# Softplus in another order: excess on GpSimd, logarithm with a bias, underflow test on VectorE

### What is the reference?

```python
def _rmsnorm(x, w):
    return x * jax.lax.rsqrt(jnp.mean(x * x, axis=-1, keepdims=True) + EPS) * w
...
delta = jax.nn.softplus(dt @ dt_proj_w + dt_proj_b)
y = _selective_scan(xr, delta, A, Bm, Cm, D)
```

### What was edited?

ScalarE's pass 1 + e is gone. VectorE forms w = (e + 1) - 1 in one operation; GpSimd subtracts w from e (the rounding error, now with the other sign, so that the rest adds it); ScalarE takes the logarithm of w + 1 by a bias and waits for GpSimd's subtraction. The test for underflow goes from three GpSimd operations to one VectorE operation against a bound formed once. The mean of squares gets its 1/D in ScalarE's square, and epsilon on VectorE.

```diff
-            def one_plus(j, c):
-                act.wait_ge(exp_done, 3 * j + c + 1)
...
-                nc.scalar.activation(du[:, j % NG, c, :], dl[:, j % NG, c, :], ACT.Identity,
-                                     bias=1.0).then_inc(u1_done, 1)
-
             def logarithm(j, c):
-                act.wait_ge(err_done, 3 * j + c + 1)
-                nc.scalar.activation(du[:, j % NG, c, :], du[:, j % NG, c, :], ACT.Ln).then_inc(ln_done, 1)
+                act.wait_ge(excess_done, 3 * j + c + 1)
+                nc.scalar.activation(du[:, j % NG, c, :], du[:, j % NG, c, :], ACT.Ln, bias=1.0).then_inc(ln_done, 1)
...
-                pe.wait_ge(below_ready, CI * (j + 1))
+                pe.wait_ge(below_ready, j + 1)
...
-            def scale_squares(j):
-                pool.wait_ge(ms_ready, 4 * j + 4)
-                t = slice(j % NG * SG, (j % NG + 1) * SG)
-                nc.gpsimd.tensor_scalar(ms[:, t], ms[:, t], 1.0 / D, EPS_RMS, ALU.mult, ALU.add).then_inc(ms_scaled, 1)
...
+            def excess(j, c):
+                pool.wait_ge(w_done, 3 * j + c + 1)
+                nc.gpsimd.tensor_tensor(dl[:, j % NG, c, :], dl[:, j % NG, c, :], du[:, j % NG, c, :],
+                                        ALU.subtract).then_inc(excess_done, 1)
+
             def rest(j, c):
-                pool.wait_ge(err_done, 3 * j + c + 1)
+                pool.wait_ge(excess_done, 3 * j + c + 1)
                 pool.wait_ge(relu_done, 3 * j + c + 1)
                 nc.gpsimd.tensor_tensor(relu_s[:, c, :], relu_s[:, c, :], dl[:, j % NG, c, :],
-                                        ALU.subtract).then_inc(rest_done, 1)
+                                        ALU.add).then_inc(rest_done, 1)
...
-            def weakest_below(j):
-                if j >= 2:
-                    pool.wait_ge(count_ready, j - 1)
-                for c in range(CI):
-                    pool.wait_ge(delta_ready, 3 * j + c + 1)
-                    nc.gpsimd.tensor_scalar(below[:, j % 2, c:c + 1], dmin[:, j % 2, c:c + 1],
-                                            weakest[:, j // NG, c:c + 1], UNDERFLOW, ALU.mult,
-                                            ALU.is_le).then_inc(below_ready, 1)
...
             for i in range(9):
                 if i - 2 in CHUNKS:
+                    excess(i - 2, 0)
+                    excess(i - 2, 1)
                     rest(i - 2, 0)
+                    excess(i - 2, 2)
                     rest(i - 2, 1)
                     rest(i - 2, 2)
                     step_times_input(i - 2, 0)
...
+            def raise_squares(j):
+                dve.wait_ge(ms_ready, 4 * j + 4)
+                t = slice(j % NG * SG, (j % NG + 1) * SG)
+                nc.vector.tensor_scalar(ms[:, t], ms[:, t], EPS_RMS, None, ALU.add).then_inc(ms_raised, 1)
...
-            def error(j, c):
+            def beyond_one(j, c):
                 g = j % NG
-                dve.wait_ge(u1_done, 3 * j + c + 1)
-                nc.vector.scalar_tensor_tensor(dl[:, g, c, :], du[:, g, c, :], 1.0, dl[:, g, c, :],
-                                               ALU.subtract, ALU.subtract).then_inc(err_done, 1)
+                dve.wait_ge(exp_done, 3 * j + c + 1)
+                if j >= NG:
+                    dve.wait_ge(t_ready, 3 * (j - NG) + c + 1)
+                nc.vector.tensor_scalar(du[:, g, c, :], dl[:, g, c, :], 1.0, 1.0, ALU.add, ALU.subtract).then_inc(w_done, 1)
...
+            def weakest_below(j):
+                dve.wait_ge(delta_ready, 3 * j + 3)
+                if j >= 2:
+                    dve.wait_ge(count_ready, j - 1)
+                nc.vector.tensor_tensor(below[:, j % 2, :], dmin[:, j % 2, :], enough[:, j // NG, :],
+                                        ALU.is_ge).then_inc(below_ready, 1)
```

More of the change, by code:

```diff
@@ L133, in build @@
         weakest = sb("weakest", [P, NL, CI])
+        enough = sb("enough", [P, NL, CI])
         below = sb("below", [P, 2, CI])
@@ L190, in build @@
         idf_ready, idx_ready = sem("idf_ready"), sem("idx_ready")
-        ms_ready, ms_scaled, rstd_ready, xs_ready = (sem(n) for n in ("ms_ready", "ms_scaled", "rstd_ready", "xs_ready"))
+        ms_ready, ms_raised, rstd_ready, xs_ready = (sem(n) for n in ("ms_ready", "ms_raised", "rstd_ready", "xs_ready"))
         tr_ready, xt_ready = sem("tr_ready"), sem("xt_ready")
@@ L196, in build @@
         xp_ready, dbl_ready, bc_ready = sem("xp_ready"), sem("dbl_ready"), sem("bc_ready")
-        s_ready, abs_done, relu_done, exp_done, u1_done, err_done, ln_done, rest_done, delta_ready, du_ready = (
-            sem(n) for n in ("s_ready", "abs_done", "relu_done", "exp_done", "u1_done", "err_done", "ln_done",
+        s_ready, abs_done, relu_done, exp_done, w_done, excess_done, ln_done, rest_done, delta_ready, du_ready = (
+            sem(n) for n in ("s_ready", "abs_done", "relu_done", "exp_done", "w_done", "excess_done", "ln_done",
                              "rest_done", "delta_ready", "du_ready"))
@@ L230, in build @@
         IN_LOADS, XP_LOADS, OUT_LOADS, LATE_LOADS = 16 * 6, 16 * 3, 16, 16 * 8
-        PREP = 5
+        PREP = 7
         def seqs(ap):
@@ L326, in exponential @@
                                      scale=-1.0).then_inc(exp_done, 1)
-            def one_plus(j, c):
-                act.wait_ge(exp_done, 3 * j + c + 1)
-                if j >= NG:
-                    act.wait_ge(t_ready, 3 * (j - NG) + c + 1)
-                nc.scalar.activation(du[:, j % NG, c, :], dl[:, j % NG, c, :], ACT.Identity,
-                                     bias=1.0).then_inc(u1_done, 1)
             def logarithm(j, c):
-                act.wait_ge(err_done, 3 * j + c + 1)
-                nc.scalar.activation(du[:, j % NG, c, :], du[:, j % NG, c, :], ACT.Ln).then_inc(ln_done, 1)
+                act.wait_ge(excess_done, 3 * j + c + 1)
+                nc.scalar.activation(du[:, j % NG, c, :], du[:, j % NG, c, :], ACT.Ln, bias=1.0).then_inc(ln_done, 1)
             def silu_input(j, c):
@@ L375, in square_sums @@
                     nc.scalar.activation(xsr[:, j % 2, i, :], h[:, t, :], ACT.Square,
-                                         accum_out=ms[:, t:t + 1]).then_inc(ms_ready, 1)
+                                         scale=D ** -0.5, accum_out=ms[:, t:t + 1]).then_inc(ms_ready, 1)
             def states_act(j):
@@ L400, in _ @@
                     positive_part(i - 4, 0)
-                    one_plus(i - 4, 0)
                     magnitude(i - 4, 1)
@@ L405, in _ @@
                     magnitude(i - 4, 2)
-                    one_plus(i - 4, 1)
                     exponential(i - 4, 2)
@@ L409, in _ @@
                     first_tap(i - 3, 0)
-                if i - 4 in CHUNKS:
-                    one_plus(i - 4, 2)
-                if i - 3 in CHUNKS:
                     first_tap(i - 3, 1)
@@ L1355, in _ @@
             gather(0)
-            def scale_squares(j):
-                pool.wait_ge(ms_ready, 4 * j + 4)
-                t = slice(j % NG * SG, (j % NG + 1) * SG)
-                nc.gpsimd.tensor_scalar(ms[:, t], ms[:, t], 1.0 / D, EPS_RMS, ALU.mult, ALU.add).then_inc(ms_scaled, 1)
             def root_inverse_in(j):
-                pool.wait_ge(ms_scaled, j + 1)
+                pool.wait_ge(ms_raised, j + 1)
                 t = slice(j % NG * SG, (j % NG + 1) * SG)
                 nc.gpsimd.tensor_tensor(rstd[:, t], ms[:, t], neg_half[:, t], ALU.pow).then_inc(rstd_ready, 1)
+            def excess(j, c):
+                pool.wait_ge(w_done, 3 * j + c + 1)
+                nc.gpsimd.tensor_tensor(dl[:, j % NG, c, :], dl[:, j % NG, c, :], du[:, j % NG, c, :],
+                                        ALU.subtract).then_inc(excess_done, 1)
             def rest(j, c):
-                pool.wait_ge(err_done, 3 * j + c + 1)
+                pool.wait_ge(excess_done, 3 * j + c + 1)
                 pool.wait_ge(relu_done, 3 * j + c + 1)
                 nc.gpsimd.tensor_tensor(relu_s[:, c, :], relu_s[:, c, :], dl[:, j % NG, c, :],
-                                        ALU.subtract).then_inc(rest_done, 1)
+                                        ALU.add).then_inc(rest_done, 1)
             def step_times_input(j, c):
@@ L1417, in _ @@
                 if i in CHUNKS:
-                    scale_squares(i)
                     root_inverse_in(i)
@@ L1430, in _ @@
                     add_first(i - 2, 0)
-                    weakest_below(i - 2)
                     add_first(i - 2, 1)
@@ L1500, in ones_columns @@
                 nc.gpsimd.memset(va[b][:, :, :, HD:HD + 1], 1.0).then_inc(ones_col, 1)
+            excess(7, 0)
+            excess(7, 1)
             rest(7, 0)
+            excess(7, 2)
             rest(7, 1)
@@ L1513, in _ @@
             add_first(7, 0)
-            weakest_below(7)
             root_inverse(1)
@@ L1667, in _ @@
             nc.vector.tensor_reduce(weakest[:, :, :], decay[:, :, :, 1:], AX_X, ALU.max).then_inc(prep, 1)
+            dve.wait_ge(prep, 5)
```

(20 more changed lines are left out.)

### What did one profiled run look like?

How to read it: one execution, slowest core, us unless ns; L and a number is a source line. 1 busy time by engine, 2 the same in 40 slices (tenths; PEclk the granted TensorE clock), 3 DMA queues, 4 the chain that set the end, 5 groups by cost and what they waited for, 6 DMA issues and landing times.

```text
span 408.2 us, 6860 instructions
## 1 busy us (share of the span) xinstructions
PE 363.5 (89%) x2012; PEld 202.1 (49%) x2012; DVE 325.3 (80%) x672; ACT 275.8 (68%) x510; POOL 274.1 (67%) x350
## 2 busy tenths in 40 slices
PE   0389798999999999999997999999999999999765
PEld 0324133246354453353532796684564664566554
DVE  2059899989899899998999988458687888779732
ACT  2267989989989988989978622443657575565541
POOL 5537547877798899897987975505546456748851
PEclk9999989699999999999999789999999999999999
DMA  6743000000000000000000000000000000000001
GB/s 152 212 139 68 8 0 0 1 2 1 0 2 2 0 2 1 1 2 0 2 1 1 2 0 2 0 2 2 1 2 12 11 21 1 21 10 19 24 15 36
DMA packets 7057, 7.92 MB, mean 19 GB/s; under 512 B 1615, under 2 KB 6056, under 8 KB 7017
## 3 DMA queue, kind: packets, MB, share of 16 engines
q1 hardware_dynamic: 5382, 5.71, 4.6%
q0 software_dynamic: 768, 1.57, 1.9%
q10 hardware_dynamic: 866, 0.17, 0.3%
HBM read 5.87 MB, written 1.57 MB: 18 GB/s over the span
## 4 chain that ended last, share of the span: by engine, by line
PE 57%; POOL 13%; ACT 11%; issue 10%; DVE 7%; DMA 1%; DVEq 0%; POOLq 0%; ACTq 0%
PE bank L679 7%; PE bank L653 5%; PE bank L829 5%; PE bank L728 4%; PE bank L889 4%; PE bank L920 3%; PE bank L683 3%; PE bank L933 3%; POOL pair L1391 2%; PE bank L970 2%; PE bank L955 2%; PE bank L743 2%; POOL arena L1397 2%; PE bank L892 2%; POOL du L1376 2%
## 5 line engine op out<-in xcount | busy, mean ns | idle before, releaser
L679 PE MATMUL bank<-ring,win 128*128 128x512 f32 x96 | 55.3, 664 | 6.2 <-DVE pair L1721 3.7
L1721 DVE SCALAR_TENSOR_TENSOR pair<-bank,cw,pair 128x508 f32<-128x508 f32 (+2 forms) x72 | 51.0, 731 | 10.1 <-ACT pair L307 8.6
L1370 POOL TENSOR_TENSOR arena<-arena,dl 128x512 f32<-128x512 f32 x24 | 41.3, 1728 | 14.2 <-DVE dl L1713 10.8
L653 PE MATMUL bank<-ident 128*128 128x128 f32 x266 | 40.5, 300 | 9.2 <-ACT arena L528 4.7
L653 PEld LDWEIGHTS bank<-ident 128*128 128x128 f32 x266 | 34.6, 204 | 25.5 <-issue 12.1
L1376 POOL TENSOR_TENSOR du<-dl,pair 128x512 f32<-128x512 f32 x24 | 30.6, 1275 | 23.8 <-DVE dmin L1730 23.8
L1397 POOL TENSOR_TENSOR arena<-arena 128x512 f32<-128x512 f32 x24 | 37.7, 1570 | 9.9 <-DVE arena L1757 9.4
L829 PE MATMUL bank<-wout,pair 128*128 128x192 f32 x192 | 35.4, 342 | 0.0
L829 PEld LDWEIGHTS bank<-wout,pair 128*128 128x128 f32 x192 | 32.8, 199 | 1.8 <-issue 1.8
L483 ACT ACTIVATE du<-bank 128x512 f32<-128x512 f32 x48 | 25.1, 598 | 10.5 <-PE bank L920 10.4
L679 PEld LDWEIGHTS bank<-ring,win 128*128 128x128 f32 x96 | 15.6, 198 | 33.3 <-issue 16.1
(11 more groups left out here) (174 smaller groups left out, 910.9 us busy)
## 6 DMA issues: line engine op xcount, KB each, us to landing
out<-h SPq DMA_DIRECT2D x16, 96.0 KB, 1.6
win<-in_w SPq DMA_DIRECT2D x2, 384.0 KB
arena<-ffn_in_t SPq DMA_DIRECT2D x1, 768.0 KB
wout<-out_w SPq DMA_DIRECT2D x2, 288.0 KB
win_rest<-in_w SPq DMA_DIRECT2D x2, 192.0 KB
arena<-ffn_out_t SPq DMA_DIRECT2D x1, 384.0 KB
wa<-w_qkv SPq DMA_DIRECT2D x1, 384.0 KB
h<-emb,idx POOLq DMA_INDIRECT x16, 6.1
```

Of the source, the lines that this page charges most:

```text
L653: nc.tensor.matmul(bank[:, b, 0:P], ident[:, :], ident[:, :], start=True, stop=True)
L679: nc.tensor.matmul(bank[:, IN_BANKS[m], :], win[:, j // NG, m * P:(m + 1) * P], xtr[:, j % 2, m % 2, :], start=True, stop=False)
L1370: nc.gpsimd.tensor_tensor(relu_s[:, c, :], relu_s[:, c, :], dl[:, j % NG, c, :], ALU.subtract).then_inc(rest_done, 1)
L1721: nc.vector.scalar_tensor_tensor(acc, seqs(bank[:, X_BANKS[c], :])[:, :, 0:LEN - tap], cw[:, j // NG, c, TAPS - 1 - tap:TAPS - tap], acc, ...
```

### How long did it take before?

| | before |
|---|---|
| time, median of 3 runs | 410.81 us (409.86 to 411.18) |
| profiled execution, its own time | 410.03 us |
| span of the profiled execution | 408.2 us |
| TensorE (PE) busy | 363.5 us, 89% |
| VectorE (DVE) busy | 325.3 us, 80% |
| ScalarE (ACT) busy | 275.8 us, 68% |
| GpSimd (POOL) busy | 274.1 us, 67% |

### What was predicted before the run?

TensorE was taken to be close to the limit in the eight chunks, capping the gain at about 0.9 us each. Net -0.3 us a chunk took 410.8 to 408.4, a little more in the first chunks to 408.0 us, range 403.5 to 413.0.

### What happened to the run time?

Run time went up by 2.8%.

The changed kernel took 422.92 us, median of 10 runs (421.32 to 429.68); the kernel before, in the same comparison, 410.87 us (10 runs). The ratio is 1.0278, with a 95% interval of 1.0239 to 1.0318: 2.8% slower, about 12 us. Some executions of a kernel run longer than the rest, at a lower mean granted clock; the medians include them, ratios and intervals leave them out. The span of the profiled execution is 421.8 us, against 408.2 us before.

What follows compares the result with a forecast made beforehand.

Steps and rivals of the forecast that it cites:

- TensorE bounds the chunks and waits for GpSimd's test; taking the test off can give up to 0.9 us a chunk: Tower chunks: TensorE is close to the limit, so a chunk can give back at most about 0.9 us, some 7 in eight.
- VectorE saves 1.5 us a chunk, for a pass of 475 ns replaces one of 974: Softplus on VectorE: a one-operand pass, priced at 475 ns from the feed-forward, replaces a two-operand 974 ns pass, saving 1.5 us.
- VectorE's two small operations cost about 0.2 us: VectorE in each chunk: its two tiny new operations add about 0.2 us.
- VectorE stalls about 2.3 us for the product, and the older wait of 0.9 us for the root goes: VectorE waits about 2.3 us at channel group 0's product; its 0.9 us wait for GpSimd's root falls away.
- The chain grows by one GpSimd pass and one more sum: Softplus chain: a subtraction and one more sum stand between VectorE's last pass and group 0's product, 2.6 us or more.
- Net about -0.3 us a chunk: Per chunk: the stall against VectorE's saving, the vanished root wait and GpSimd's earlier start nets about -0.3 us.
- an earlier start of GpSimd: GpSimd in each chunk: starting earlier was counted as a gain against VectorE's stall, with no size given.
- Eight equal chunks, the first a little better: Eight tower chunks at -0.3 us each give 408.4; the first chunks, with VectorE fuller, gain a little more: 408.0 us.
- The way to a slower end that the prediction named: GpSimd passes stretch, the stall passes 3 us, each chunk loses 0.4 us: 414 us; slower by over 0.3% had chance 0.28.

### Why was the prediction wrong?

Forecast: 408.0 us, range 403.5 to 413.0, faster at 0.50. Measured: 422.92 us.

The main cause of the slowdown is the one pass that the change puts on GpSimd inside softplus, the subtraction of w from e: with it alone left out (e itself was then added in place of the rounding error) the kernel took 401.87 us, 21.0 us less than the changed kernel and 9 us less than the kernel before. It acts in more than one way. As a wait: with its result not awaited by the logarithm, and the product moved ahead of two sums in GpSimd's queue, but the pass itself still there, the kernel took 415.22 us, 7.7 us less than the changed one. The other 13.3 us remained with the pass on GpSimd: VectorE's same work is stretched from 23.8 to about 25.3 us a chunk beside it, and later GpSimd passes come late. How these 13.3 us divide, no run separates. Part of the 21.0 us shows as slower TensorE work: in the profiled executions TensorE was busy 371.3 us with the subtraction and 358.5 us without it, for the same 2012 instructions, at a mean granted clock of 0.95 and 0.98. Whether the waits bring the lower clock on was not tested.

Step by step (the scan layers run as eight chunks; a chunk's time is read between two of the flags that VectorE raises, one a chunk):

- *TensorE bounds the chunks and waits for GpSimd's test; taking the test off can give up to 0.9 us a chunk.* Right, and a little more: with softplus as before and the test on VectorE a chunk fell from 26.76 to 25.6 us, TensorE busy without a gap, and the kernel took 407.38 us against 411.15 us for the kernel before in that comparison.
- *VectorE saves 1.5 us a chunk, for a pass of 475 ns replaces one of 974.* This is the step that failed. The new pass took 804 ns, the old one 907 in the same stretch, and VectorE's sum that forms the step size rose from 852 to 981 ns. VectorE's busy time in a regular chunk did not fall: 25.60 us before and 25.66 after. The price was taken from the feed-forward, where GpSimd was busy 105.24 of 183 us; in the chunks it was busy 96.15 of 112 us, from 88 to 200 us. With the subtraction left out the same two passes took 490 and 708 ns, so it is the added GpSimd pass that takes the saving away. The Trainium skill, "SBUF — State Buffer", section "SBUF: two separate sides", says that one pair of ports is held by either a GpSimd operation or a VectorE operation in a two-port mode (or a VectorE operation with two inputs in SBUF, beside a GpSimd operation that reads SBUF), that the one which starts first holds it for its whole length, and that the other blocks. The trace agrees in kind: the pass begun at 128.01 us, beside a GpSimd sum from 127.81 to 129.09, ended at 129.37 and took 1.36 us; the shortest of these passes took 0.41 us. As it ended 0.28 us behind the sum, less than those 0.41 us, a part of it ran beside the sum, if the ends in the trace are exact.
- *VectorE's two small operations cost about 0.2 us.* They measured 0.80 and 0.25 us, together 1.05 us a chunk. No row that the prediction names stood behind the 0.2.
- *VectorE stalls about 2.3 us for the product, and the older wait of 0.9 us for the root goes.* Right in kind: it waited 1.4 to 1.8 us for GpSimd's product of step and input, and the wait for GpSimd's inverse root of the norm was gone.
- *The chain grows by one GpSimd pass and one more sum.* Incomplete. ScalarE's logarithm waits for the subtraction as well (1.70 us), and through ScalarE's first tap of the convolution, which comes behind it, this holds VectorE: with the product alone moved ahead of two sums in GpSimd's queue, VectorE's wait for the product went, but the chunk fell only from 27.72 to 27.05 us.
- *Net about -0.3 us a chunk.* The terms that had a price come to 2.3 - 1.5 - 0.9 = -0.1, and to +0.1 with the two small operations; the rest, an earlier start of GpSimd, had none. The regular chunks lost 0.95 us each. VectorE's idle time rose by 0.9 us (1.16 to 2.06), which is near the forecast of the waits; its busy time rose by 0.06 us where the forecast let it fall by 1.3. So the miss in the regular chunks is the saving on VectorE.
- *Eight equal chunks, the first a little better.* The first flag came 0.7 us later (70.69 to 71.38), and behind it VectorE was not the fuller engine: before the change it was idle 2.32 us from flag 1 to 2, TensorE 0.19. The last three intervals between flags lost 3.2, 2.3 and 3.5 us, which the sum did not have: TensorE was idle there only 0.8 us longer in all, but busy 8.3 us longer, with a mean granted clock of 0.89, 0.88 and 0.84 instead of 1.00, 0.87 and 0.93. Without the subtraction the three took 25.60, 25.07 and 29.60 us instead of 29.98, 26.94 and 32.83. That the chain through softplus is less hidden at the handover to attention would be another reason; no run tests it.

The way to a slower end that the prediction named, stretched GpSimd passes and a stall of over 3 us, at 414 us in all, happened in half. The new GpSimd passes stretched, to 1.86 us instead of 1.27, but the stall stayed under 1.8 us. What had no price is that VectorE's own passes stretch as well.

### What carries over to other kernels?

Price a pass on VectorE or GpSimd from rows where the other engine is as busy as it will be there; here the same VectorE pass took 0.41 to 1.36 us. Before work goes from a full engine into a chain, list all that wait for its result, here the logarithm and the sum, and follow each to the engine that closes the ring. A change made of several moves should be timed in parts: the moved test was worth 1%, and the new softplus hid it.

### What did the runs show of the hardware that was not expected?

A VectorE operation on 4 columns took 0.80 us. In the changed kernel the epsilon began at 138.38 us and ended at 139.18, beside a GpSimd product from 137.87 to 139.15; in the kernel without the subtraction an earlier one, begun at 51.62 beside a product from 50.65 to 51.92, took 0.32 us and ended at 51.94. It ended each time with the GpSimd pass, to within 0.03 us, so its length was GpSimd's remaining time. With no GpSimd operation beside it, at 28.78 us in the changed kernel, it took 0.16 us. On GpSimd itself, in the kernel before, three tests on 128x1 took 3.48 us together and the 128x4 scaling 1.20 us.

TensorE's granted clock fell in the profiled execution of the changed kernel in the last chunks, at 200 to 202 us to 0.50, the lower of its two levels (1.2 instead of 2.4 GHz):

```profile
160.00:184.00 24.00, 21.98 (x83) 10.69 (x83) 22.43 (x35) 20.58 (x37) 19.04 (x15) 1.00 0.00 1
...
196.00:202.00 6.00, 4.55 (x9) 1.78 (x10) 6.00 (x11) 3.88 (x6) 2.96 (x3) 0.72 0.00 0
...
208.00:214.00 6.00, 6.00 (x19) 3.82 (x18) 4.53 (x8) 4.86 (x7) 4.91 (x4) 0.57 0.01 3
```

In the second of these stretches the six matmuls of L717 (bank<-pair,wx) took 4.24 us instead of 2.77, behind 1.64 us in which TensorE waited for ScalarE. The same wait, 1.62 us, stood a chunk earlier at full clock, so it does not by itself decide the fall. The interval concerned took 29.98 us against 27.72 for the one before it, with TensorE idle as long (2.04 and 2.02 us) and busy 2.2 us longer: about 2.3 us of the 13.6 came with the lower clock. In the kernel before the clock fell too, but one interval later (mean 0.87 and 0.93 in the last two).
